# Second attention: values held as weights in 32-column tiles, probabilities normalised on GpSimd, output written transposed

## Chip, core and metric

The kernel runs on one core of one Trainium2 chip. The metric is the device time of one launch in microseconds (us), a median over several runs. The engines are named as the profile names them: PE is TensorE (PEld its weight loads), DVE is VectorE, ACT is ScalarE, POOL is GpSimd and SP is SyncE, which issues loads.

## What is computed

64 sequences of 64 tokens with 128 features, all in 32-bit floats: a cross-attention layer with 16 heads of 64 features and a gated feed-forward branch, then a self-attention layer with 16 heads of only 8 features, then a mixture of 8 experts with one expert per token.

```python
# first layer (xattn), on x and ctx, heads of 64 features, one K and V for all heads
sim = einsum('bhid,bjd->bhij', q, k); attn = softmax(sim, axis=-1)
out = einsum('bhij,bjd->bhid', attn, v) ... @ Wo
out = out + silu(gate) * h @ Wff2
# second layer (ffn), 16 heads of D = 8 features
hn = layernorm(x, ln1_g, ln1_b)
q = hn @ wq + bq;  k = hn @ wk + bk;  v = hn @ wv + bv
attn = softmax(einsum('bhqd,bhkd->bhqk', q, k) / sqrt(D), axis=-1)
o = einsum('bhqk,bhkd->bhqd', attn, v)
x = x + (o @ wo + bo)
hn2 = layernorm(x, ln2_g, ln2_b); idx = argmax(hn2 @ gate_w + gate_b)
return x + expert[idx](hn2)
```

"The second attention" below is the `softmax ... einsum ... @ wo` of the second layer.

## The kernel before

The 4096 tokens are cut into 8 groups of 512 (four tiles of 128 tokens, a tile being two sequences). The work is a software pipeline over groups: one step runs the first attention of group g together with the second attention of group g-1. The first step has only the first attention, the next seven have both (step 1, five turns of a hardware loop, and the last), and a drain step has only the second attention of the last group. After that tokens are sorted by expert and 39 blocks of 128 rows go through the experts.

Each engine has its own instruction list, written out by hand, and runs it strictly in that order; semaphores tie the lists together. Nothing reorders the work, so the place of each call in `body(s)` of each engine is what decides. Within a step there is a loop over the four tiles p. For tile p of a step with both attentions the lists read:

- PE: scores of the first attention (`scores1(p)`); at p = 0 also the projections k2, q2, v2; two feed-forward products (`fg`, `fh`); transposes of the second attention's probabilities of the tile before (`turn_probs("2", p-1)`); `scores2(p)`; `values1(p-1)`; `values2(p-1)`; `turn_probs("1", p)`. After the loop: the feed-forward part of the output, `turn_probs("2", 3)`, `values1(3)`, `values2(3)`, and the output products, with the transposes "O" and the product "P" of the second attention among them, then the transposes X, G and C of rows for what follows.
- DVE: row maximum and subtraction for the first attention (L852, L853), the gate (`gated`, L917, L922), row sum and reciprocal of the first attention (L857, L858), maximum and subtraction for the second attention (again L852, L853), and `out2(p-1)` (L905 to L911), which divides the second attention's output by its row sums.
- ACT: `tanh`, exponential of the first attention (L721), copies of transposed probabilities (L636, L637), copies of the first attention's output (`out1`, L644), exponential of the second attention (L734).
- POOL: `spread` (L543), which lays the keys of the second attention out per head with a mask, two instructions a tile, and `normalise` (L551), which divides the first attention's probabilities by their sum.

In `values2` (L1164) the transposed probabilities pT2 of two heads are the weights (128x128) and the values are the moving operand. A block of ones beside the values gives the row sums for nothing, so the second attention's probabilities are used without being normalised; each product is 108 columns wide (three pairs of heads, 36 columns each) although only the columns of its own pair count. The output stands as rows, has to be transposed ("O", L1302) and copied to o2T (L752) before it is multiplied by wo2 ("P", L1308).

Two PSUM banks, `shared0` and `shared1`, are used in turn for all products other than scores and transposes (`psum_uses`, L51). SP issues the loads at the start in one queue (L443 to L470): first group, weights, and then the rest of x and of the context, 28 tiles each.

## Time and profile before

| | |
|---|---|
| median of 3 runs | 764.57 us (763.14 to 765.95) |
| span of the profiled execution | 766.6 us |
| mean granted TensorE clock | 0.954 |
| PE busy | 672.7 us (88%), 4583 instructions |
| PEld busy | 463.7 us (60%) |
| DVE busy | 504.7 us (66%) |
| ACT busy | 390.3 us (51%) |
| POOL busy | 320.1 us (42%) |

The page gives no time for the profiled execution other than its span, which is 2.0 us above the median. The sections of the page over the span (40 slices of 19 us, digits are tenths busy) show where the engines are full:

```profile
PE   2598999999999999999999999997999577349995
DVE  4183688488848884886687669755775644527774
ACT  4354556365635654566446544654454122048882
POOL 5022174136334543544265315531453172217775
PEclk9989999999999999999999999999999888559998
```

PE is busy nine tenths or more from the fourth slice to the 31st, which are the steps with both attentions. Its clock stands near full there and falls in the drain step, slices 32 to 36. The chain that ended last names the engines in these shares:

```profile
PE 52%; issue 18%; POOL 13%; DVE 7%; DMA 4%; ACT 3%; SPq 1%; POOLq 0%; DVEq 0%; ACTq 0%
```

"issue" is time in which an engine waited for nothing that the profile shows. A matrix product in 32-bit floats appears as two MATMUL instructions and two weight loads, a transpose as one. A merged row of the timeline such as "x16" gives the time from the first start to the last end.

### The profile page before, as it was taken

How to read it: one execution, taken by the hardware profiler on the slowest of the kernel's cores; microseconds unless marked ns; L12 is line 12 of the kernel's file. 1: busy time of each engine (PE TensorE's matmuls, PEld its weight loads, DVE VectorE, ACT ScalarE, POOL GpSimd, SP SyncE). 2: the span in 40 equal slices, each digit the busy share in tenths (PEclk: the TensorE clock that was granted, in tenths of full speed). 3: DMA queues.
4: the chain of work that ended last, by engine and by line, in shares of the span. 5: the costliest groups of instructions: out<-in, count | busy, mean ns of one | idle time of the engine just before them, and what ended most of it. 6: DMA issues, size and time to landing. Idle time of an engine off the chain costs nothing.

```text
span 766.6 us, 14131 instructions
## 1 busy us (share of the span) xinstructions
PE 672.7 (88%) x4583; PEld 463.7 (60%) x4583; DVE 504.7 (66%) x1421; ACT 390.3 (51%) x632; POOL 320.1 (42%) x278
## 2 busy tenths in 40 slices
PE   2598999999999999999999999997999577349995
PEld 1364566566656665666566666755666236249995
DVE  4183688488848884886687669755775644527774
ACT  4354556365635654566446544654454122048882
POOL 5022174136334543544265315531453172217775
PEclk9989999999999999999999999999999888559998
DMA  5900000000000000000000000022000000143331
GB/s 149 317 7 0 1 1 1 1 1 1 2 28 0 0 0 27 0 0 4 24 0 0 21 7 0 0 62 90 1 2 28 0 1 27 35 99 101 98 97 34
DMA packets 17248, 24.32 MB, mean 32 GB/s; under 512 B 3119, under 2 KB 12596, under 8 KB 17216
## 3 DMA queue, kind: packets, MB, share of 16 engines
q1 hardware_dynamic: 13856, 17.06, 7.6%
q0 software_dynamic: 2784, 6.32, 2.5%
q10 hardware_dynamic: 576, 0.53, 0.3%
q8 instruction: 18, 0.29, 0.2%
q14 instruction: 14, 0.11, 0.1%
HBM read 16.40 MB, written 7.95 MB: 32 GB/s over the span
## 4 chain that ended last, share of the span: by engine, by line
PE 52%; issue 18%; POOL 13%; DVE 7%; DMA 4%; ACT 3%; SPq 1%; POOLq 0%; DVEq 0%; ACTq 0%
PE shared L1108 25%; PE score L1108 19%; PE transposed L1154 6%; POOL kspread L543 3%; DMA expert_all<-in_ctx 3%; POOL sorted_in L559 2%; POOL rstd_next L499 2%; POOL prob L551 2%; POOL rstd_rows L499 2%; DVE stat_next L808 1%; PE shared L1104 1%; DMA sorted_in<-filling 1%; PE transposed L1334 1%; DVE next_at L944 1%; DVE sum L857 0%
## 5 line engine op out<-in xcount | busy, mean ns | idle before, releaser
L543 POOL TENSOR_TENSOR kspread<-k2T,head_mask 128x1024 f32<-128x1024 f32 x64 | 120.3, 1903 | 12.7 <-ACT k2T L716 12.7
L551 POOL TENSOR_TENSOR prob<-prob,inv 128x1024 f32<-128x1024 f32 x32 | 60.8, 1901 | 130.3 <-DVE inv L858 130.3
L852 DVE TENSOR_REDUCE max<-score 128x16 f32<-128x1024 f32 x64 | 77.0, 1203 | 37.8 <-PE score L1108 36.2
L499 POOL TENSOR_TENSOR rstd_rows<-var_rows,minus_half 128x4 f32<-128x4 f32 x24 | 24.4, 1017 | 146.0 <-DVE var_rows L815 146.0
L853 DVE TENSOR_TENSOR prob<-score,max 128x1024 f32<-128x1024 f32 x64 | 78.4, 1225 | 2.2
L1108 PEld LDWEIGHTS shared<-v2block,pT 128*128 128x128 f32 x512 | 61.3, 196 | 25.7 <-ACT oT L644 14.9
L1154 PE MATMUL transposed<-ident,prob 128*128 128x128 f32 x512 | 67.6, 276 | 4.5 <-POOL prob L551 4.5
L1154 PEld LDWEIGHTS transposed<-ident,prob 128*128 128x128 f32 x512 | 59.3, 143 | 19.2 <-issue 11.6
L1108 PE MATMUL shared<-v2block,pT 128*128 128x108 f32 x512 | 66.4, 282 | 4.1 <-ACT pT L637 4.1
L636 ACT COPY pT<-transposed 128x512 f32<-128x512 f32 x64 | 37.0, 578 | 64.7 <-PE transposed L1154 64.4
L1108 PE MATMUL score<-kspread,q2T 128*64 128x512 f32 x256 | 62.0, 605 | 3.8 <-POOL kspread L543 3.3
L1108 PE MATMUL shared<-pT,vblock 128*128 128x512 f32 x128 | 62.8, 613 | 2.3 <-ACT pT L637 2.3
L1108 PE MATMUL score<-kblock,qT 128*64 128x128 f32 x1024 | 64.1, 279 | 0.0
L1108 PEld LDWEIGHTS score<-kblock,qT 128*64 128x64 f32 x1024 | 56.4, 139 | 6.0 <-issue 6.0
L1108 PE MATMUL score<-oT,wo_s 128*128 128x512 f32 x128 | 58.8, 594 | 0.8 <-ACT oT L644 0.8
L499 POOL TENSOR_TENSOR rstd_next<-var_next,minus_half 128x8 f32<-128x8 f32 (+1 forms) x16 | 21.2, 1326 | 84.8 <-DVE var_next L815 58.0
L644 ACT COPY oT<-shared 128x512 f32<-128x512 f32 x64 | 37.6, 587 | 31.2 <-PE shared L1108 31.2
L734 ACT ACTIVATE prob<-prob 128x1024 f32<-128x1024 f32 x32 | 33.9, 1060 | 33.8 <-DVE prob L853 33.8
L704 ACT COPY qT<-shared 128x512 f32<-128x512 f32 x64 | 37.5, 586 | 17.6 <-PE shared L1108 14.6
L721 ACT ACTIVATE prob<-prob 128x1024 f32<-128x1024 f32 x32 | 33.8, 1056 | 24.3 <-DVE prob L853 24.3
L905 DVE RECIPROCAL inv<-shared 64x16 f32<-64x16 f32 x64 | 16.3, 255 | 44.9 <-PE shared L1108 44.5
L559 POOL DMA_INDIRECT sorted_in<-rows_out,position_i x32 | 31.7, 991 | 32.3 <-DVE position_i L948 24.1
(175 smaller groups left out, 1344.7 us busy)
## 6 DMA issues: line engine op xcount, KB each, us to landing
qT<-sorted_in SPq DMA_DIRECT2D x39, 128.5 KB
expert_all<-in_experts SPq DMA_DIRECT2D x2, 2312.0 KB, 10.1
sorted_in<-filling SPq DMA_DIRECT2D x5, 128.5 KB, 6.0
out_x<-qT,token_i POOLq DMA_INDIRECT x39, 2.4
sorted_in<-filling ACTq DMA_DIRECT2D x4, 128.5 KB, 4.8
kspread<-in_wq SPq DMA_DIRECT2D x1, 512.0 KB, 3.8
kspread<-in_wff SPq DMA_DIRECT2D x1, 512.0 KB, 4.7
wo_s<-in_wo SPq DMA_DIRECT2D x1, 512.0 KB, 6.1
```

Source lines behind the costliest of these rows:

```text
L499: nc.gpsimd.tensor_tensor(rstd[which][:, 0:n], var[which][:, 0:n], minus_half[:, 0:n], ALU.pow).then_inc(done, 1)
L543: ins = nc.gpsimd.tensor_tensor(kspread[:, p % 2, b], k2T[:, None, at:at + SEQ].to_broadcast([P, HEADS, SEQ]), head_mask[:, :, None].to_br ...
L551: nc.gpsimd.tensor_tensor(prob[:], prob[:], inv1[:, p % 2, :, None].to_broadcast([P, HEADS, SEQ]), ALU.mult).then_inc(prob1_ready, 1)
L559: nc.gpsimd.indirect_dma_start(out=sorted_in, out_offset=bass.IndirectOffsetOnAxis(ap=position_i[:, t:t + 1], axis=0), in_=rows_out[:, t, ...
L636: nc.scalar.copy(to[:, 0:HP // 2, :], transposed[:, 0:HP // 2, :])
L644: nc.scalar.copy(oT[:, :, at:at + SEQ], bank[:].rearrange("p (h i) -> p h i", h=HP)))
L704: free(s, f"Q{h}", nc.scalar.copy(qT[:, h, :], take(s, f"Q{h}")[:]))
L734: nc.scalar.activation(prob[:], prob[:], ACT.Exp, scale=SCALE2).then_inc(exp2_done, 1)
L852: step(nc.vector.reduce_max(mx, score[:], AX_X))
L853: nc.vector.tensor_tensor(prob[:], score[:], mx[:, :, None].to_broadcast([P, HEADS, SEQ]), ALU.subtract).then_inc(free_sem, 1)
L1108: return nc.tensor.matmul(to, lhsT, rhs, start=start, stop=stop)
L1154: last = nc.tensor.transpose(transposed[:, h, :], prob[:, 2 * h:2 * h + 2, :], ident[:])
```

## The change

1. Values as weights. `v2block` is laid out so that two heads of one sequence give a block of 128 rows (two times 64 keys) and 32 columns (two heads of 8 features, the other 16 columns zero). `values2` now issues 16 products a tile instead of 8, each with such a block as weights and 64 columns of pT2 moving, into one of four strips of 32 PSUM rows. The output comes out with features on rows and tokens on columns, so the transposes "O" and their copy are gone.
2. The row sums no longer come with the product. DVE sums the exponentials of the second attention (`invert_sum`, which was there for the first attention) straight behind its subtraction, and POOL multiplies the probabilities by the reciprocal (`normalise2`). The transposes wait for `prob2_ready` and no longer for `exp2_done`.
3. `out2` moves from DVE to ACT and becomes one copy of 128x256 out of PSUM, placed ahead of the exponential of the second attention.
4. `wo2` is stored in two halves with zero rows between, and "P" becomes 8 products (two accumulated for each tile) in place of 4. It is loaded in four pieces, after the constants are ready, where it was one load before that.
5. `yT` shares a buffer with `tanh_g`, and `hnT` with a half of `o2T`. `psum_uses` loses the entry "O", so the banks of what follows it swap.

The core of the diff:

```diff
-        v2block = sb("v2block", [P, GB, HP + PAIRS - 1, 2, D2 + 1])
+        v2block = sb("v2block", [P, GB, HP, VW // D2, D2])
@@ SP: loads at the start
-            for to, of in ((wq2_s, wq2), (wk2_s, wk2), (wv2_s, wv2), (wo2_s, wo2)):
+            for to, of in ((wq2_s, wq2), (wk2_s, wk2), (wv2_s, wv2)):
                 sp.dma_start(to[:], of).then_inc(weights_in, 16)
             sp.wait_ge(const_ready, 1)
             sp.dma_start(gw_s[:, 0:EXPERTS], gate_w).then_inc(weights_in, 16)
+            wo2_pairs = wo2.rearrange("(a q r) n -> q r a n", a=2, q=QUADS)
+            for q in range(QUADS):
+                sp.dma_start(wo2_s[q * VW:q * VW + 2 * D2], wo2_pairs[q]).then_inc(weights_in, 16)
@@ POOL
+            nc.gpsimd.memset(wo2_s[:], 0.0)
             step(nc.gpsimd.memset(below[:], 1.0))
-            for c in range(2):
-                step(nc.gpsimd.memset(v2block[c * SEQ:(c + 1) * SEQ, :, 0:HP, c, D2:D2 + 1], 1.0))
+            def normalise2(s, p):
+                prob = buffers(s, "2", p)[1]
+                pool.wait_ge(inv2_ready, s.item2(p) + 1)
+                nc.gpsimd.tensor_tensor(prob[:], prob[:], inv2[:, p % 2, :, None].to_broadcast([P, HEADS, SEQ]),
+                                        ALU.mult).then_inc(prob2_ready, 1)
                 for p in range(TILES):
-                    if s.attn1:
+                    if s.attn2 and s.attn1 and p:
+                        normalise2(s, p - 1)
+                    if s.attn1 and not (s.attn2 and p):
                         normalise(s, p)
                     if s.attn2 and p + 1 < TILES:
                         if p:
                             pool.wait_ge(score2_full, s.item2(p - 1) + 1)
                         spread(s, p + 1)
+                    if s.attn1 and s.attn2 and p:
+                        normalise(s, p)
+                    if s.attn2 and not s.attn1:
+                        normalise2(s, p)
+                if s.attn1 and s.attn2:
+                    normalise2(s, TILES - 1)
@@ ACT
+            def out2(s, p):
+                bank = take(s, f"o2{p}")
+                free(s, f"o2{p}", nc.scalar.copy(o2T[:, :, p, :], bank[:, 0:2 * P].rearrange("p (a t) -> p a t", a=2)))
                     if s.attn1 and p:
                         out1(s, p - 1)
+                    if s.attn1 and s.attn2 and p:
+                        out2(s, p - 1)
+                    if s.attn2 and not s.attn1 and p > 1:
+                        out2(s, p - 2)
                     if s.attn2:
                         act.wait_ge(score2_free, s.item2(p) + 1)
@@ DVE
                         less_max(score, max2[:, p % 2], prob, score2_free)
-                        if s.attn1 and p:
-                            out2(s, p - 1)
-                        if not s.attn1 and p > 1:
-                            out2(s, p - 2)
+                        dve.wait_ge(exp2_done, s.item2(p) + 1)
+                        invert_sum(prob, sum2, inv2[:, p % 2], inv2_ready)
@@ PE
-                ready, item = (prob1_ready, s.item1(p)) if which == "1" else (exp2_done, s.item2(p))
+                ready, item = (prob1_ready, s.item1(p)) if which == "1" else (prob2_ready, s.item2(p))
-                own = PER_TILE * 2 * (D2 + 1)
-                for h in range(HP):
-                    last = mm(bank[:, h * own:(h + PAIRS) * own], pT2[:, h, :],
-                              v2block[:, PER_TILE * p:PER_TILE * (p + 1), h:h + PAIRS].rearrange(
-                                  "p b h c d -> p h b (c d)"))
+                for a in range(2):
+                    for b in range(PER_TILE):
+                        for q in range(QUADS):
+                            h = QUADS * a + q
+                            last = mm(bank[q * VW:(q + 1) * VW, a * P + b * SEQ:a * P + (b + 1) * SEQ],
+                                      v2block[:, PER_TILE * p + b, h].rearrange("p c d -> p (c d)"),
+                                      pT2[:, h, b * SEQ:(b + 1) * SEQ])
                 if s.attn2:
                     wait_read(pe, s, f"o2{TILES - 1}")
-                    done(s, "O", turn(claim(s, "O"), o2))
-                w_part(range(FC + 2, FC + 3))
-                if s.attn2:
-                    wait_read(pe, s, "O")
                     bank = claim(s, "P")
                     for t in range(TILES):
-                        last = mm(bank[:, t * P:(t + 1) * P], o2T[:, t * P:(t + 1) * P], wo2_s[:])
+                        for a in range(2):
+                            last = mm(bank[:, t * P:(t + 1) * P], o2T[:, a, t, :], wo2_s[:, a, :], start=(a == 0),
+                                      stop=(a == 1))
```

How the lists of the engines move is seen in the loop body of a step with both attentions. On POOL, tiles 0 and 1 before (register instructions and second halves of pairs left out; kspread is the spread keys, prob1 and prob2 the probabilities of the first and second attention, inv1 and inv2 their reciprocal sums):

```order
L543 TENSOR_TENSOR kspread<-k2T,head_mask 128x1024 [waits bank_free0]
...
L551 TENSOR_TENSOR prob1<-prob1,inv1 128x1024 [waits inv1_ready]
L543 TENSOR_TENSOR kspread<-k2T,head_mask 128x1024 x2
...
L551 TENSOR_TENSOR prob1<-prob1,inv1 128x1024 [waits inv1_ready]
...
L543 TENSOR_TENSOR kspread<-k2T,head_mask 128x1024 [waits score2_full]
```

and now:

```order
L548 TENSOR_TENSOR kspread<-k2T,head_mask 128x1024 [waits bank_free0]
...
L556 TENSOR_TENSOR prob1<-prob1,inv1 128x1024 [waits inv1_ready]
L548 TENSOR_TENSOR kspread<-k2T,head_mask 128x1024 x2
...
L562 TENSOR_TENSOR prob2<-prob2,inv2 128x1024 [waits inv2_ready]
L548 TENSOR_TENSOR kspread<-k2T,head_mask 128x1024 [waits score2_full]
...
L556 TENSOR_TENSOR prob1<-prob1,inv1 128x1024 [waits inv1_ready]
```

A third kind of instruction, the normalisation of prob2 of the tile before, now stands ahead of the spread keys of the next tile; and from tile 1 on the normalisation of prob1 stands behind those keys, where it stood ahead of them.

On DVE, tile 1 of the same step before, from the subtraction of the first attention's maximum on (score1 and score2 are the scores in PSUM, o2 the rows of the second attention's output):

```order
L853 TENSOR_TENSOR prob1<-score1,max1 128x1024 [waits dve_done]
L917 SCALAR_TENSOR_TENSOR tanh_g<-tanh_g,shared0 128x512 [waits tanh_done]
L922 TENSOR_TENSOR ffT<-tanh_g,shared1 128x512 [waits bank_full1]
L857 TENSOR_REDUCE sum1<-prob1 128x16 [waits exp1_done]
L858 RECIPROCAL inv1<-sum1 128x16 [waits dve_done]
L852 TENSOR_REDUCE max2<-score2 128x16 [waits score2_full]
L853 TENSOR_TENSOR prob2<-score2,max2 128x1024 [waits dve_done]
L905 RECIPROCAL inv2<-shared0 64x16 [waits bank_full0]
L909 TENSOR_TENSOR o2<-shared0,inv2 64x128 [waits dve_done]
L852 TENSOR_REDUCE max1<-score1 128x16 [waits score1_full]
```

and now:

```order
L882 TENSOR_TENSOR prob1<-score1,max1 128x1024 [waits dve_done]
L928 SCALAR_TENSOR_TENSOR tanh_g<-tanh_g,shared0 128x512 [waits tanh_done]
L933 TENSOR_TENSOR ffT<-tanh_g,shared1 128x512 [waits bank_full1,bank_free0]
L886 TENSOR_REDUCE sum1<-prob1 128x16 [waits exp1_done]
L887 RECIPROCAL inv1<-sum1 128x16 [waits dve_done]
L881 TENSOR_REDUCE max2<-score2 128x16 [waits score2_full]
L882 TENSOR_TENSOR prob2<-score2,max2 128x1024 [waits dve_done]
L886 TENSOR_REDUCE sum2<-prob2 128x16 [waits exp2_done]
L887 RECIPROCAL inv2<-sum2 128x16 [waits dve_done]
L881 TENSOR_REDUCE max1<-score1 128x16 [waits score1_full]
```

The four small instructions of out2 are replaced by a full-size sum and a small reciprocal, and the sum waits for ACT's exponential with nothing between the subtraction and it. On ACT, the same tile before and now (pT1 and pT2 are the transposed probabilities, oT and o2T the outputs of the two attentions):

```order
L721 ACTIVATE prob1<-prob1 128x1024 [waits score1_free]
L636 COPY pT2<-transposed 128x512 [waits tr_full]
L644 COPY oT<-shared0 128x8x64 [waits bank_full0]
L644 COPY oT<-shared1 128x8x64 [waits bank_full1]
L734 ACTIVATE prob2<-prob2 128x1024 [waits score2_free]
```

```order
L744 ACTIVATE prob1<-prob1 128x1024 [waits score1_free]
L655 COPY pT2<-transposed 128x512 [waits tr_full]
L663 COPY oT<-shared0 128x8x64 [waits bank_full0]
L663 COPY oT<-shared1 128x8x64 [waits bank_full1]
L667 COPY o2T<-shared0 128x2x128 [waits bank_full0]
L761 ACTIVATE prob2<-prob2 128x1024 [waits score2_free]
```

The new copy waits for `values2` of the tile before, and the exponential of the second attention is queued behind it.

## Rows read from the trace of the kernel before

**Rows 1.** Windows: stretch, its us, busy us (instructions) of PE, PEld, DVE, ACT, POOL, clock.

```profile
339.98:350.86 10.88, 10.88 (x84) 7.55 (x83) 8.52 (x13) 7.46 (x13) 5.62 (x3) 1.00 0.00 0
```

**Rows 2.** Timeline, an inner tile: start us, us, engine, line, names, count [idle before].

```profile
348.50 1.23 DVE L852 TENSOR_REDUCE max<-score 128x16 f32<-128x1024 f32 x1 [1.63 <-PE score L1108]
...
350.86 1.94 PE L1108 MATMUL score<-kspread,q2T 128*64 128x512 f32 x8
...
352.31 1.21 DVE L857 TENSOR_REDUCE sum<-prob 128x16 f32<-128x1024 f32 x1
...
353.73 1.16 DVE L852 TENSOR_REDUCE max<-score 128x16 f32<-128x1024 f32 x1
...
353.89 1.90 POOL L551 TENSOR_TENSOR prob<-prob,inv 128x1024 f32<-128x1024 f32 x1 [5.24 <-DVE inv L858]
...
354.55 2.02 PE L1108 MATMUL shared<-v2block,pT 128*128 128x108 f32 x16
...
354.92 1.23 DVE L853 TENSOR_TENSOR prob<-score,max 128x1024 f32<-128x1024 f32 x1
356.18 1.06 ACT L734 ACTIVATE prob<-prob 128x1024 f32<-128x1024 f32 x1 [0.85 <-DVE prob L853]
...
356.40 1.03 PE L1154 MATMUL transposed<-ident,prob 128*128 128x128 f32 x8
...
357.47 0.59 ACT L636 COPY pT<-transposed 128x512 f32<-128x512 f32 x1 [0.23 <-PE transposed L1154]
...
357.95 0.59 ACT L637 COPY pT<-transposed 128x512 f32<-128x512 f32 x1
```

**Rows 3.** Timeline, V projection: weight tiles of 64 columns, 64 columns moving.

```profile
378.31 1.15 PE L1108 MATMUL shared<-wv_s,cnT 128*64 128x64 f32 x32
```

**Rows 4.** Timeline, tile 0 into tile 1 of the same step.

```profile
323.55 3.76 POOL L543 TENSOR_TENSOR kspread<-k2T,head_mask 128x1024 f32<-128x1024 f32 x2
...
323.74 1.23 DVE L852 TENSOR_REDUCE max<-score 128x16 f32<-128x1024 f32 x1
...
326.25 1.06 ACT L734 ACTIVATE prob<-prob 128x1024 f32<-128x1024 f32 x1 [0.32 <-DVE prob L853]
...
328.15 1.04 PE L1154 MATMUL transposed<-ident,prob 128*128 128x128 f32 x8
...
329.12 1.94 PE L1108 MATMUL score<-kspread,q2T 128*64 128x512 f32 x8
```

**Rows 5.** Timeline, PE, end of the same step.

```profile
360.71 1.04 PE L1154 MATMUL transposed<-ident,prob 128*128 128x128 f32 x8
...
367.00 0.60 PE L1104 MATMUL shared<-ident,o 128*128 128x128 f32 x4
...
367.44 1.02 PE L1108 MATMUL score<-oT,wo_s 128*128 128x512 f32 x2
...
368.30 1.14 PE L1108 MATMUL shared<-wo_s,q2T 128*128 128x128 f32 x8
...
369.27 4.46 PE L1108 MATMUL score<-oT,wo_s 128*128 128x512 f32 x10
```

**Rows 6.** Timeline, SP at the start of the launch.

```profile
14.46 0.43 SPq L462 DMA_DIRECT2D gb_s<-in_gate_b  x1
```

**Rows 7.** The chain of waits at the start: start us, us, what.

```profile
16.41 17.64 DMA expert_all<-in_ctx
```

**Rows 8.** Timeline of the drain step, POOL.

```profile
616.67 14.91 POOL L543 TENSOR_TENSOR kspread<-k2T,head_mask 128x1024 f32<-128x1024 f32 x8 [6.13 <-ACT k2T L716]
```

**Rows 9.** Timeline of the drain step, PE.

```profile
606.95 0.49 PE L1108 MATMUL score<-chosen_wide,below 128*128 128x128 f32 x2 [3.72 <-DVE chosen_wide L937]
...
611.81 1.11 PE L1104 MATMUL shared<-ident,hn 128*128 128x128 f32 x4 [4.15 <-DVE hn L829]
...
645.55 3.64 PE L1108 MATMUL shared<-v2block,pT 128*128 128x108 f32 x16 [1.16 <-ACT pT L637]
```

**Rows 10.** Timeline of the drain step, DVE.

```profile
653.38 0.69 DVE L1018 TENSOR_TENSOR z<-z,shared 128x512 f32<-128x512 f32 x1 [3.00 <-PE shared L1108]
```

47 lines of the change are left out of this document (17 added, 30 removed).

## The prediction, made before the changed kernel ran

> **What bounds the kernel now.** I read the section of 40 slices first: PE is full from the fourth slice to the 31st at nearly full clock, so seven steps with both attentions make most of the time. The windows of one inner tile say it exactly [rows 1]: in 10.88 us PE is busy for 10.88, DVE for 8.52, ACT for 7.46, POOL for 5.62. PE is the bound, but DVE has only 2.4 us to spare. The page's chain of waits agrees (PE 52%). Then I read the timeline of one inner tile in full [rows 2], to have the start of each instruction relative to the second attention's scores, `scores2`, whose start I call 0 (350.86). The values of the second attention start at 3.69 (354.55) and the next transposes at 5.54 (356.40), so PE spends 1.85 us a tile on what the change makes cheaper. The same timeline says how far DVE, ACT and POOL run behind PE, and that decides here, since the change puts a sum and a multiplication between the exponential and the transposes that PE needs before its next `scores2`.
>
> The page gives the profiled execution no time but its span of 766.6 us, 2.0 above the median of 764.57. I work out the difference on the trace and add it to the median.
>
> **The values product.** A tile now has 16 products (32 MATMUL instructions) with 32 weight columns and 64 moving ones; the trace has none like them. The nearest row has weight tiles of 64 columns and the same 64 moving: 32 instructions in 1.15 us, 36 ns each, of which about 0.06 is the tail of the last [rows 3]. Half as many weight columns and twice as many tiles side by side could at best halve that, 18 ns; at worst nothing is gained on today's 1.85 us, 57 ns each. I take 34 ns, 1.1 us, and 0.1 for going into the narrower tiles: 1.2 us in place of 1.85.
>
> The Trainium skill (TensorEngine Tiling (Array Packing), Performance Considerations) advises just this swap with column tiling where few columns move. TensorE: Matmul & The Clock Gate (Part 1) adds a floor of about 25 ns from start to start, which would make it 0.9 us with the 0.1 for going in, and the total some 8 us less by the same sum (0.3 in each of two loops, the last transposes and the last values of seven steps); the 36 ns of the row stay above it.
>
> **The new path in an inner tile.** PE, DVE, ACT and POOL now form a loop from one `scores2` to the next [rows 2]:
>
> - `values2` starts at 3.69 and ends at 4.9. The copy of its output, now on ACT and ahead of the exponential, starts at 4.95. Two 128x512 copies start 0.48 apart (357.47, 357.95); for 128x256 I take 0.3 (0.24 to 0.48). So as far as ACT's queue goes, the exponential starts at e = 5.25 (today 356.18, 5.32, when DVE's subtraction is done).
> - From there: exponential 1.06, hand-over 0.05, sum to POOL's start 1.58 (352.31 to 353.89, reciprocal included), normalisation 1.90, hand-over 0.13, transposes to the next `scores2` 0.97. Together 5.69.
>
> The exponential also needs DVE's subtraction, so DVE's own loop is worked out too. From the start of a sum to the next maximum it takes 1.42 (352.31 to 353.73), and from the first attention's maximum to the second's 5.23 (348.50 to 353.73), since `out2` is gone. Sum of the second attention at e + 1.11, first maximum at e + 2.53, second maximum at e + 7.76 = 13.01. That is 2.07 after the next `scores2` at 10.94, and just where its scores are full (1.94 later). The subtraction is done at 2.07 + 1.19 + 1.26 = 4.52 (353.73, 354.92, 356.18), before 5.25, so ACT's queue decides and DVE keeps pace with nothing to spare.
>
> The loop takes 5.25 + 5.69 = 10.94 us against 10.88: PE's work falls to 10.88 - 0.65 = 10.23, and all that it saves goes into a wait of 0.7 us ahead of the transposes of prob2. POOL itself has time: its three parts are 7.56 us. Its order (normalise prob2, spread, normalise prob1) gives prob1 at 4.6 (e + 4.59 for prob2, less one loop, then 3.76 and 1.90), before PE needs it at 4.9. Cost: 2 inner tiles a step, 0.1 us together. At 18 ns the loop is 10.4, at 57 ns 11.7.
>
> **From tile 0 to tile 1.** Here PE waits for the first time, because tile 0 has no values to multiply between `scores2` and the transposes [rows 4]. The exponential ends at 327.31; then 0.05, 1.58, 1.90 and 0.13 put the transposes at 330.97, today 328.15: 2.82 us lost. POOL is free (its spread ends at 327.31) and nothing else is late. PE has nothing to put in: its list is strict and the scores and feed-forward products of tile 1 stand ahead. DVE reaches tile 1's first maximum at 327.36 + 1.42 = 328.78, today 326.76, and keeps its distance to PE from there. From below: if the sum cost nothing, POOL's 2.03 less the 0.84 by which PE is behind the exponential would still be lost, 1.2 us. From above: if DVE's sum came behind tile 1's maximum and subtraction, 2.5 more, but the list rules that out.
>
> The Trainium skill (GPSIMD Engine Reference, Engine selection) speaks against this part: elementwise work on two tensors belongs on VectorE, GpSimd is about twice as slow. The rows agree in direction: 1.90 on POOL against 1.23 for DVE's subtraction of the same size.
>
> **End of a step** [rows 5]. The last transposes wait as well: at e + 4.72 = 9.97 after `scores2`, today 9.85 (360.71), +0.12. Behind them PE has 12.86 us to the transposes X. Of these `values2` gives back 0.65, "O" with its copy 0.44 (367.00 to 367.44), and "P" doubles, 0.97 more (368.30 to 369.27): -0.12. Moving P earlier by one output chunk helps nobody, since PE fills the gap anyhow. DVE's statistics for the next rows and POOL's scatter stand behind the new sum and normalisation and may hold the transposes G back a little, for which I put 0.1. The swapped banks and shared buffers cost nothing: each is read well before it is claimed.
>
> Per step: 2.82 + 0.12 + 0.12 - 0.12 + 0.1 = 3.0 us, seven steps 21 us. With 18 ns it is 0.9 a step (the inner tiles give back 0.9, the end 1.0), with 57 ns 5.8.
>
> **Start.** SP's queue gets three loads more ahead of the big ones for x and the context, and the moved one: four of 0.43 + 0.05 us [rows 6], 1.9 in all. The queue waits for POOL's constants, which lose two small memsets and gain one. The context's landing, 17.64 us after its issue at 16.41, is in the chain of waits [rows 7]: I take +1.5 us. Bounds: 0 if the transfer hides it, 2 if each costs in full.
>
> **Drain.** POOL spreads keys for 14.91 us without a pause [rows 8] and PE waits for them. Now normalisations stand between the spreads: ahead of the last spread stand two of 1.90, and POOL first waits 3.6 us for the first (scores from 620.5, then 1.99, 2.45, 1.11 and 1.58 make 627.6; two spreads end at 624.1). So the last spread ends at 631.58 + 7.4 = 639.0. The last `scores2` starts there and the last transposes, behind 1.99, 2.45, 1.11, 1.58 and 2.03, at 648.3. Then copies of 1.1, `values2`, a short copy and a doubled "P" at a low clock (today 3.64 us for `values2` there [rows 9]): the addition to z comes at 654 to 657.5, today 653.38 [rows 10]. I take +3.
>
> **Sum.** 21 + 1.5 + 3 = 25.5 us; 764.6 + 25.5 = 790 us.
>
> **Rivals.**
>
> 1. The values product gains nothing (57 ns). For it: each product has its own weights, so loads double in number. Against it: 36 ns in [rows 3], where loads are as many. 7 x 5.8 + 1.5 + 3 = 45: 810 us.
> 2. It gains twice as much (18 ns), the exponential starts at 4.7: 7 x 0.9 + 4.5 = 11: 776 us.
> 3. The faster end: PE's saved work counts and the sum and normalisation hide behind PE's other work. Place: the transposes of the second attention in tile 1; it decides whether prob2 is normalised before PE has finished its feed-forward products at 328.15. Then four tiles save 0.65 each, the end adds 0.5: -2.1 a step, 7 x 2.1 = 15 less, 4.5 more: 754 us. Against it: the exponential alone ends at 327.31, leaving 0.84 us for 3.66 us of work.
> 4. The clock falls. PE idles 2.8 us in each tile 1. In the drain it idles 3.72 and 4.15 us and the four transposes behind take 1.11 us, against 0.60 for "O" at full clock [rows 5, 9]. If the shorter gap does the same, some 3 us of products a step take twice as long: 7 x 3 = 21 more, 811 us. No gap of this length in the trace decides it.
> 5. That the change doesn't do what it says: the four strips might not run side by side. That is rival 1 in its price.
>
> **How the numbers follow.** Forecast (25 to 40 ns) 0.60, rival 1 (with 5) 0.13, rival 2 0.15, rival 3 0.04, rival 4 0.08. Range of the forecast alone 783 to 798. The whole range, 776 to 808, takes in rival 2 and most of the way to 1 and 4. About 0.5%, 3.8 us, is what a measurement can tell from no change. Faster is rival 3: 0.04. Slower is the rest, 0.93, with 0.03 kept for no change, the stretch between rivals 2 and 3.
>
> **What would show it.** In the profile after: PE idle before the second attention's transposes released by POOL's prob, about 2.8 us in tile 1 and 0.7 in the later ones; `values2` at 1.1 to 1.2 us a tile; ACT's second exponential starting behind the o2T copy, not behind DVE; a tile of 10.9 us; a step longer by 3; the context landing at 35.5. It is wrong if tile 1 starts its transposes near 328 on the same scale, if `values2` takes under 0.8 or over 1.6, or if the clock row shows low values in the middle slices.

## The result and the profile after

The changed kernel takes 789.08 us (median of 4 runs, 785.61 to 791.58) against 763.89 us (median of 4) for the kernel before: a ratio of 1.032, 95% interval 1.030 to 1.034. In a later series the same kernel took 796.08 us against 767.80, ratio 1.038 (1.034 to 1.043). The span of its first profiled execution is 783.8 us, the shortest of its series, and of the second (called "repeat" below) 793.3 us; before it was 766.6.

I cut the three spans at the first `scores2` of each step (us; the difference from before in brackets):

| part | before | after | after, repeat |
|---|---|---|---|
| start, up to the first `scores2` | 99.45 | 97.47 (-2.0) | 100.92 (+1.5) |
| seven steps with both attentions | 521.13 | 535.50 (+14.4) | 541.86 (+20.7) |
| drain and the rest | 146.02 | 150.83 (+4.8) | 150.52 (+4.5) |

The page of the profile after, its busy times, two of the 40-slice rows and the chain:

```profile
PE 653.5 (83%) x5127; PEld 427.9 (55%) x5127; DVE 523.5 (67%) x1357; ACT 393.2 (50%) x656; POOL 380.7 (49%) x309
...
PE   2698989998999899899989998997899566439995
...
PEclk9999999999999999999999999998999777559998
...
PE 28%; POOL 27%; issue 23%; DVE 11%; ACT 5%; DMA 4%; SPq 1%; POOLq 0%; DVEq 0%; ACTq 0%
...
L1160 PE MATMUL transposed<-ident,prob 128*128 128x128 f32 x512 | 72.3, 286 | 40.5 <-POOL prob L562 34.3
L886 DVE TENSOR_REDUCE sum<-prob 128x16 f32<-128x1024 f32 x64 | 77.9, 1217 | 39.9 <-ACT prob L761 39.7
```

PE does 19 us less work than before and its digits have eights and sevens where only nines stood. In the chain POOL rose from 13% to 27% and PE fell from 52% to 28%: the new normalisation on POOL (L562) ends 34.3 us of the waits ahead of the transposes. DVE stands still for 39.7 us ahead of its sums, waiting for the exponential: it issues the second attention's sum right behind the subtraction, and nothing can pass it.

An inner tile, the timeline after (start, duration, then the instruction; it answers to [rows 2], and its `scores2` starts at 334.16):

```profile
337.94 0.65 PE L1114 MATMUL shared<-pT,v2block 128*32 128x64 f32 x32
...
338.64 1.09 PE L1160 MATMUL transposed<-ident,prob 128*128 128x128 f32 x8
338.66 0.37 ACT L667 COPY o2T<-shared 128x256 f32<-128x256 f32 x1
338.93 1.06 ACT L761 ACTIVATE prob<-prob 128x1024 f32<-128x1024 f32 x1
...
340.02 1.22 DVE L886 TENSOR_REDUCE sum<-prob 128x16 f32<-128x1024 f32 x1 [1.40 <-ACT prob L761]
...
341.61 1.90 POOL L562 TENSOR_TENSOR prob<-prob,inv 128x1024 f32<-128x1024 f32 x1 [3.02 <-DVE inv L887]
...
343.64 1.09 PE L1160 MATMUL transposed<-ident,prob 128*128 128x128 f32 x8 [0.41 <-POOL prob L562]
...
344.66 0.65 PE L1114 MATMUL score<-kspread,q2T 128*64 128x512 f32 x2
```

The last row is cut at the edge of the view; only two of its eight MATMULs are in it. This is the forecast loop, link by link: values, copy, exponential, sum, normalisation, transposes, next `scores2`. The values take 0.70 from start to start and the tile 10.50 us, against 10.88 before.

From tile 0 to tile 1 (answers to [rows 4]), first the step from 323.38, then the next one, which starts at 398.97:

```profile
331.11 1.90 POOL L562 TENSOR_TENSOR prob<-prob,inv 128x1024 f32<-128x1024 f32 x1 [1.62 <-DVE inv L887]
...
333.14 1.09 PE L1160 MATMUL transposed<-ident,prob 128*128 128x128 f32 x8 [2.64 <-POOL prob L562]
...
334.16 1.94 PE L1114 MATMUL score<-kspread,q2T 128*64 128x512 f32 x8
...
408.74 1.09 PE L1160 MATMUL transposed<-ident,prob 128*128 128x128 f32 x8 [2.65 <-POOL prob L562]
409.76 3.59 PE L1114 MATMUL score<-kspread,q2T 128*64 128x512 f32 x8
```

and the windows around it (PE, PEld, DVE, ACT, POOL busy, then the granted clock):

```profile
323.38:334.16 10.78, 7.55 (x63) 4.97 (x63) 9.29 (x13) 3.49 (x5) 8.67 (x5) 1.00 0.00 0
...
401.32:408.57 7.25, 4.59 (x46) 3.63 (x46) 5.90 (x7) 2.73 (x4) 5.63 (x5) 1.00 0.00 0
408.57:414.00 5.43, 5.26 (x18) 2.04 (x19) 3.68 (x6) 2.02 (x3) 5.43 (x4) 0.69 0.00 0
```

PE idles 2.64 us in tile 1 and `scores2` comes 10.78 us after that of tile 0, against 7.93. In the next step the gap is as long, but behind it the granted clock is 0.69 over the window: part of it runs at 1.2 GHz, and the same eight MATMULs take 3.59 us in place of 1.94. That tile is 12.15 us long, 1.65 more than its neighbours. This profile has two such tiles in seven steps: this one and one in the last step, where the idle is 2.14 us and the transposes behind it are slow already (1.97 us in place of 1.09, `scores2` 2.66). The repeat has four (3.52, 3.68, 3.68, 2.73), and where the clock was lower already in the transposes the step is up to 3.3 us longer than an undisturbed one (78.74 against 75.4).

### The profile page after: what moved, and what is told of

It is laid out like the page before. It is cut to its first block, busy times and chain, and to the rows that moved or that the text cites. A ratio compares the mean times of both kernels' runs of the same rounds, so it can differ in the third digit from the quotient of the medians.

```text
span 783.8 us, 15055 instructions
## 1 busy us (share of the span) xinstructions
PE 653.5 (83%) x5127; PEld 427.9 (55%) x5127; DVE 523.5 (67%) x1357; ACT 393.2 (50%) x656; POOL 380.7 (49%) x309
## 4 chain that ended last, share of the span: by engine, by line
PE 28%; POOL 27%; issue 23%; DVE 11%; ACT 5%; DMA 4%; SPq 1%; POOLq 0%; DVEq 0%; ACTq 0%
PE shared L1114 13%; PE score L1114 11%; POOL kspread L548 10%; POOL prob L562 6%; POOL prob L556 4%; DVE sum L886 3%; POOL sorted_in L570 3%; PE transposed L1160 3%; DMA expert_all<-in_ctx 2%; POOL rstd_next L505 2%; ACT prob L761 2%; POOL rstd_rows L505 2%; DVE stat_next L837 1%; PE shared L1110 1%; DMA sorted_in<-filling 1%
## 5 line engine op out<-in xcount | busy, mean ns | idle before, releaser
L1160 PE MATMUL transposed<-ident,prob 128*128 128x128 f32 x512 | 72.3, 286 | 40.5 <-POOL prob L562 34.3
L886 DVE TENSOR_REDUCE sum<-prob 128x16 f32<-128x1024 f32 x64 | 77.9, 1217 | 39.9 <-ACT prob L761 39.7
L562 POOL TENSOR_TENSOR prob<-prob,inv 128x1024 f32<-128x1024 f32 x32 | 60.9, 1902 | 88.2 <-DVE inv L887 88.2
L1160 PEld LDWEIGHTS transposed<-ident,prob 128*128 128x128 f32 x512 | 57.2, 145 | 67.0 <-issue 38.9
L556 POOL TENSOR_TENSOR prob<-prob,inv 128x1024 f32<-128x1024 f32 x32 | 60.8, 1901 | 47.5 <-DVE inv L887 47.5
L1114 PE MATMUL score<-kspread,q2T 128*64 128x512 f32 x256 | 65.8, 636 | 4.9 <-POOL kspread L548 4.4
L628 POOL DMA_INDIRECT out_x<-qT,token_i x39 | 38.7, 992 | 11.5 <-issue 11.5
```

What stands on the lines that cost most here:

```text
L556: nc.gpsimd.tensor_tensor(prob[:], prob[:], inv1[:, p % 2, :, None].to_broadcast([P, HEADS, SEQ]), ALU.mult).then_inc(prob1_ready, 1)
L562: nc.gpsimd.tensor_tensor(prob[:], prob[:], inv2[:, p % 2, :, None].to_broadcast([P, HEADS, SEQ]), ALU.mult).then_inc(prob2_ready, 1)
L628: nc.gpsimd.indirect_dma_start(out=out, out_offset=bass.IndirectOffsetOnAxis(ap=token_i[:, slot, a:a + 1], axis=0), in_=y_rows[slot][:, a, ...
L886: step(nc.vector.reduce_sum(sm[:], prob[:], AX_X))
L1114: return nc.tensor.matmul(to, lhsT, rhs, start=start, stop=stop)
L1160: last = nc.tensor.transpose(transposed[:, h, :], prob[:, 2 * h:2 * h + 2, :], ident[:])
```

## The experiments

Each was timed in three rounds beside the kernel before; the ratio is to that kernel. "s2(n)" is the first `scores2` of tile n, and three distances s2(0) to s2(3) and a step are given from the steps without a fallen clock.

**The same kernel again.** No edit; it asks how far the first profile stands for the kernel.

> The changed kernel once more, for a second profile. The first profile was of the shortest of four runs (783.8 us of span, mean clock 0.947; the others 785.9 to 789.8 at 0.938 to 0.940). Theory C: this profile has more low-clock scores2 behind the gap in tile 1 than two, 1.65 us each, and they make up the difference in span. Rival: the steps are alike and the difference lies at the start (landing of the context 14.2 us after its issue in the first profile, 17.6 in the kernel before) or in the experts.

Measured: 796.08 us, ratio 1.038, span 793.3. The distances 10.80, 10.50, 10.50 are those of the first profile, and the undisturbed step of 75.91 is near its 75.41 to 75.73. The context lands 17.68 us after its issue, not 14.17, and the clock falls in four steps. So both the theory and its rival hold in part: 6.4 us of the difference in span lie in the steps and 3.5 at the start. The first profile was of the shortest run of its series, and the median holds more low clock than it showed.

**No normalisation.** POOL's `normalise2` is gone and the transposes follow the exponential. Sum, copy and narrow products stay.

```diff
-                    if s.attn2 and s.attn1 and p:
-                        normalise2(s, p - 1)
-                if s.attn1 and s.attn2:
-                    normalise2(s, TILES - 1)
-                ... if which == "1" else (prob2_ready, s.item2(p))
+                ... if which == "1" else (exp2_done, s.item2(p))
```

> The changed kernel with POOL's multiplication of the second attention's probabilities left out; PE's transposes wait for ACT's exponential again. DVE's sum and reciprocal stay where they are, behind the wait for that exponential. Left out: the second attention is not normalised. Theory A (the path exponential, sum, multiplication ahead of the transposes is what costs; DVE comes next, with a loop of about 10.2 us a tile because it waits for the exponential): tile 0 to tile 1 back at about 7.9 us from scores2 to scores2 (10.8 in the changed kernel), a step 1 to 1.5 us shorter, the drain 8 us shorter, 770 to 775 us. Rival (POOL's wait is the only price and PE bounds the rest): PE's loop of 9.7 us a tile shows, 750 to 757 us. Rival (the narrow weight tiles or the clock cost the time): 785 or more.

Measured: 767.21 us, ratio 1.0012 (0.9997 to 1.0027), 3 us below the range of theory A and 10 above that of the rival; distances 7.93, 12.23, 10.38, step 74.04. The step is 1.4 us shorter than in the changed kernel, as theory A had it, but the second distance is not its 10.2. The 2.85 us of tile 1 are gone, so they came from the path through POOL. But the kernel is no faster than before, though PE has less work: the loss has moved to the next tile. The timeline of tile 1 there:

```profile
328.63 1.22 DVE L880 TENSOR_REDUCE sum<-prob 128x16 f32<-128x1024 f32 x1 [1.13 <-ACT prob L755]
...
330.05 1.16 DVE L875 TENSOR_REDUCE max<-score 128x16 f32<-128x1024 f32 x1
...
335.28 1.90 POOL L556 TENSOR_TENSOR prob<-prob,inv 128x1024 f32<-128x1024 f32 x1 [2.95 <-DVE inv L881]
...
337.24 1.09 PE L1154 MATMUL transposed<-ident,prob 128*128 128x128 f32 x8 [1.52 <-POOL prob L556]
```

`scores1` was full at 328.0, but DVE reaches its maximum only at 330.05, behind the second attention's sum, which waited 1.13 us for the exponential. From there the first attention is late until PE waits 1.52 us for prob1. In the changed kernel the same delay of DVE lies behind PE's own wait of 2.64.

**The kernel before with the sum and the normalisation.** The old values product, with what stands ahead of it in the changed kernel.

```diff
+            def normalise2(s, p): ...
+                        dve.wait_ge(exp2_done, s.item2(p) + 1)
+                        invert_sum(prob, sum2, inv3[:, p % 2], inv2_ready)
-                ... if which == "1" else (exp2_done, s.item2(p))
+                ... if which == "1" else (prob2_ready, s.item2(p))
```

> The kernel before with only the sum on DVE and the multiplication on POOL put ahead of the transposes (in the places of the changed kernel), the old product with 128-column weights, the old output on DVE and the transposes O and the product P as before. Theory A: tile 0 to tile 1 loses 2.8 us, the inner tiles are bound by DVE, which now has both the sum with its wait and out2, at about 11.4 us (10.87 before), the end of a step 0.5, the drain 6: 7 x 4.4 + 6 = 37, about 801 us. Rival (the path is hidden and the time of the changed kernel comes from its other parts): 764 to 770 us. With the changed kernel at 789, the rest of the change, alone, is then worth about 12 us less time beside this path.

Measured: 809.8 us, ratio 1.056 (1.052 to 1.061); distances 10.75, 10.87, 11.07, undisturbed step 77.98, and the clock falls in five of seven steps. The first distance is the changed kernel's, so the 2.85 us belong to this part alone. The part costs 43 us by itself, where 37 was expected; four of the five steps in which the clock falls are 1.0 to 1.6 us longer than the undisturbed one. The rest of the change (the cheaper values, their output by columns and its copy moved from DVE to ACT) gives back 14 to 19 of the 43 (0.056 less 0.038 or 0.032, of 767).

**The copy behind the exponential.** ACT's `out2` moves from ahead of the second exponential to behind it.

```diff
-                    if s.attn1 and s.attn2 and p:
-                        out2(s, p - 1)
                         nc.scalar.activation(prob[:], prob[:], ACT.Exp, scale=SCALE2).then_inc(exp2_done, 1)
+                    if s.attn1 and s.attn2 and p:
+                        out2(s, p - 1)
```

> The changed kernel with ACT's copy of the second attention's output behind the second exponential and not ahead of it. The changed kernel's exponential starts 4.77 us after scores2, behind the copy; DVE's subtraction would allow 4.5. Theory A: the loop of an inner tile goes from 10.50 to about 10.25, a step 0.6 us shorter, 784 to 786 us. Rival (the copy holds nothing up that counts): 789, no difference.

Measured: 788.4 us, ratio 1.028 (1.025 to 1.031), against 1.032 and 1.038 for the changed kernel; distances 10.80, 10.23, 10.71. The first inner tile gains the 0.27 us of the copy, the second gives 0.2 of it back:

```profile
355.41 1.06 ACT L759 ACTIVATE prob<-prob 128x1024 f32<-128x1024 f32 x1 [0.50 <-DVE prob L882]
```

With the copy out of the way the exponential waits for DVE's subtraction. ACT's queue sets the loop as forecast, but DVE's stands right behind it. The undisturbed steps, 75.09 to 75.26 us, are some 0.3 shorter, half of the 0.6 expected, and the ratios are too close to show it.

**The gap filled.** Sixteen transposes of the identity, into the bank that the next transposes overwrite, stand in PE's list ahead of the waiting ones of tile 1.

```diff
+                    if s.attn2 and p == 1 and not alone:
+                        pe.wait_ge(tr_free, tr_index(s, "2", 0))
+                        for i in range(2 * HP):
+                            nc.tensor.transpose(transposed[:, i % HP, :], ident[:], ident[:])
                     if s.attn2 and p and not alone:
                         turn_probs("2", s, p - 1)
```

> The changed kernel with 16 transposes of the identity, which nothing reads, in PE's gap of 2.65 us in tile 1, some 1.9 us of work. In the changed kernel's trace the clock fell behind this gap in two of seven steps and the following scores2 took 3.6 instead of 1.9 us, 1.65 us each. Theory C (the gap lets the clock fall, in a number of steps that differs from run to run): no low clock in the steps any more, 2 to 5 such events gone, 781 to 786 us, with less spread between runs. Rival (the falls come from something else, as in the last steps of the kernel before): same as the changed kernel, 789; if the transposes come late, up to 1 us a step more.

Measured: 783.35 us (783.21 to 785.32), ratio 1.022 (1.020 to 1.025). The distances stay 10.72, 10.50, 10.50, so useless work gains nothing on the path. But in the seven steps no `scores2` takes more than 1.94 us (in the drain one still takes 3.68). The transposes of tile 1 and the `scores2` behind them, in the step from 402.14:

```profile
411.85 1.09 PE L1160 MATMUL transposed<-ident,prob 128*128 128x128 f32 x8 [0.83 <-POOL prob L562]
...
412.87 1.94 PE L1114 MATMUL score<-kspread,q2T 128*64 128x512 f32 x8
```

The idle ahead of these transposes is the cause of the fallen clock in the steps, and it costs 1.0% to 1.6% of the kernel by the difference of ratios (1.022 against 1.032 and 1.038). The seven steps take 530.84 us here, 9.7 more than before; of the 14.4 and 20.7 of the two profiles of the changed kernel, 4.7 and 11.0 are thus the clock's.

**Sums by a product.** A way out: nothing stands ahead of the transposes. A block of ones gives the sums as 4 more products a tile, into the other half of the same bank, and DVE divides the output in place of the probabilities.

```diff
+                for q in range(QUADS):
+                    last = mm(bank[q * VW:(q + 1) * VW, 2 * P:4 * P], ones2[:].rearrange("p c d -> p (c d)"),
+                              pT2[:, q::QUADS, :])
@@ DVE, in place of the second invert_sum and of ACT's copy
+                step(nc.vector.reciprocal(inv_s[:, p % 2], bank[:, 2 * P:4 * P]...))
+                nc.vector.tensor_tensor(o2T[:, :, p, :], bank[:, 0:2 * P]..., inv_s[:, p % 2], ALU.mult)
```

> The changed kernel's product with 32-column weight tiles, but the row sums come from a second product on PE (weights of ones in 32-column tiles, 256 columns moving, four products a tile of tokens), and DVE divides at its output: reciprocal of 128x256 and multiplication of 128x256, where the kernel before has out2. No sum and no multiplication ahead of the transposes, which wait for the exponential as in the kernel before. Theory A: PE bounds again; the values take 0.65 and the sums about 0.45 us a tile against 1.85 before, four tiles a step 3.0 less, the end of a step about as long as before (O gone, P doubled), so some 2.5 to 3 us a step less than the kernel before: 743 to 750 us. Rival (something else of the change, the narrow tiles, the doubled P, or the loads at the start, costs too): 755 to 765 us.

Measured: 760.18 us, ratio 0.989 (0.987 to 0.992), the first kernel that beats both. Distances 7.94, 10.29, 10.38, step 72.54. The time is that of the rival, 755 to 765, and the step is 1.3 us shorter than before where theory A had 2.5 to 3. In its timeline of an inner tile the sums cost PE almost as much as the values, and the reciprocal of 256 columns costs DVE 1.75 us:

```profile
341.30 0.65 PE L1111 MATMUL shared<-pT,v2block 128*32 128x64 f32 x32
...
341.77 0.61 PE L1111 MATMUL shared<-pT,ones 128*32 128x256 f32 x8
...
342.72 1.75 DVE L912 RECIPROCAL inv_s<-shared 128x256 f32<-128x256 f32 x1
```

PE is busy for 10.26 of 10.38 us there, yet the weight loads of the transposes wait for POOL's prob1. Two things stand near 10.3, and the next runs separate them.

**The normalisation on DVE.** `normalise2` moves from POOL to DVE, right behind the sum.

```diff
-                        invert_sum(prob, sum2, inv2[:, p % 2], inv2_ready)
+                        step(nc.vector.reduce_sum(sum2[:], prob[:], AX_X))
+                        step(nc.vector.reciprocal(inv2[:, p % 2], sum2[:]))
+                        nc.vector.tensor_tensor(prob[:], prob[:], inv2..., ALU.mult).then_inc(prob2_ready, 1)
```

> The changed kernel with the multiplication of the second attention's probabilities on DVE, right behind its reciprocal, and not on POOL. The path is shorter by 0.67 us and a hand-over. Theory A (DVE has nothing to spare): tile 0 to tile 1 gains 0.8, but DVE's loop grows by 1.25 to about 11.4 us against 10.50, so a step is about 1.2 us longer, 795 to 799 us. Rival (what the choice of GpSimd costs is the slow multiplication itself): 0.8 us less in each of four tiles, 765 to 770 us.

Measured: 814.27 us, ratio 1.060 (1.057 to 1.063); inner tiles 11.48 to 11.51 us. The window of one, and then the timeline of DVE in it:

```profile
363.73:375.24 11.51, 9.95 (x100) 6.23 (x99) 10.07 (x12) 7.62 (x14) 1.90 (x1) 1.00 0.00 0
```

```profile
371.26 1.22 DVE L1008 TENSOR_REDUCE sum<-prob 128x16 f32<-128x1024 f32 x1 [1.12 <-ACT prob L755]
...
372.80 1.23 DVE L1010 TENSOR_TENSOR prob<-prob,inv 128x1024 f32<-128x1024 f32 x1
```

DVE works 10.07 us of the tile and stands 1.1 more behind the exponential: it is the bound, as theory A had it. But the time is far above its 795 to 799 us. The clock falls in six of the seven steps; and behind the fourth `scores2` a step is 2.3 us longer even where the clock stays full (45.95 us to the next step's first one, against 43.67 in the repeat), because PE waits 1.51 us ahead of the last transposes and 2.07 ahead of the transposes G, against 0.59 and 0.61. The multiplication itself is faster there, 1.23 us against 1.90, a factor of 1.5, and the kernel is 18 us slower for it against the repeat, which ran in the same series. The Trainium skill (GPSIMD Engine Reference, Engine selection) puts elementwise work on two tensors on VectorE. The single instruction bears that out here, the kernel does not: the engine with time to spare was the better place.

**No second sum, and then the scores first.** Two kernels that isolate what bounds the inner tile. The first takes the "no normalisation" kernel and drops the second sum too. The second adds the scores of the next tile ahead of the transposes of prob1.

```diff
@@ first: DVE
-                        dve.wait_ge(exp2_done, s.item2(p) + 1)
-                        invert_sum(prob, sum2, inv2[:, p % 2], inv2_ready)
@@ second: PE (scores1(s, p) at the loop's head only for p == 0), and a wait of DVE's subtraction
+                        if p + 1 < TILES:
+                            scores1(s, p + 1)
                         turn_probs("1", s, p)
+                if turned is not None:
+                    dve.wait_ge(tr_full, turned)
```

> e1_no_wait_norm without the second attention's sum on VectorE, so its probabilities are neither summed nor normalised; that part of the computation is left out. It asks what a step costs when the new weights are kept and nothing stands between the exponential and the transposes. Theory L (a loop of the first attention is the next bound, just below TensorE's work: transposes of prob1, scores of the next tile, maximum, subtraction, exponential, sum, normalisation on GpSimd, transposes: 1.02 + 1.97 + 0.05 + 2.51 + 1.30 + 1.49 + 1.97 = about 10.3 to 10.4): tiles 7.93, 10.38, 10.38, a step near 72, about 755 to 757 us. Rival P (TensorE's own work is the bound, 10.88 less 1.20 for the cheaper values): inner tiles 9.7, a step of 70.5, about 745 us.

> e9_no_second_sum (same part left out) with the next tile's first scores issued ahead of the transposes of prob1 on TensorE, and a wait of VectorE's subtraction for those transposes. Theory L: this opens the loop, the inner tiles fall to TensorE's own 9.7 us and the time to about 746 us. Rival: what holds the inner tile at 10.38 is VectorE's or ScalarE's queue, then the tiles stay at 10.3 to 10.4 and the time at about 755.

Measured: 741.95 us, ratio 0.968 (0.965 to 0.972), distances 7.92, 10.30, 10.38, step 71.5; and 734.82 us, ratio 0.957 (0.955 to 0.960), distances 7.92, 9.56, 9.56, step 70.83. The totals are 13 and 11 us below what theory L gave, and the first is even near its rival's 745. The distances decide, and they are those of theory L: 10.38 with the loop, 9.56 with the loop open. What theory L had too dear lies outside the inner tiles: without the second sum a step is 71.5 and not 72, the sixth one is 6.8 us shorter than before (71.39 against 78.17) and the drain with all behind it 7.5 shorter. The windows of an inner tile, first without the second sum, then with the scores first:

```profile
333.92:344.30 10.38, 9.82 (x100) 6.22 (x99) 7.41 (x9) 7.72 (x14) 1.90 (x1) 1.00 0.00 0
```

```profile
331.01:340.56 9.55, 9.55 (x99) 6.12 (x98) 7.51 (x8) 7.59 (x16) 1.90 (x1) 1.00 0.00 0
```

In the first of them PE waits 0.56 us ahead of the transposes of prob1, for POOL's prob. So 0.5 us under PE's 10.88 there stood a second loop all the time, which no wait of the kernel before showed: transposes of prob1, scores of the next tile, maximum, subtraction, exponential, sum, normalisation on POOL. Here the values save 1.2 us of PE's work a tile and the tile gains 0.5. With it open PE is busy for all of 9.55.

These two runs settle the step's end as well. "No normalisation" keeps DVE's second sum and "no second sum" drops it too; the statistics of z and the transposes G in each, in the same step:

```profile
297.74 0.87 DVE L831 BATCH_NORM_STATS2 stat_rows<-z 128x6 f32<-128x128 f32 x4 [1.61 <-DMA sorted_in<-rows_out,position_i]
...
301.71 0.65 PE L1104 MATMUL shared<-ident,rows_out 128*128 128x128 f32 x4 [0.71 <-DVE rows_out L852]
```

```profile
290.13 0.87 DVE L831 BATCH_NORM_STATS2 stat_rows<-z 128x6 f32<-128x128 f32 x4
...
294.71 0.60 PE L1102 MATMUL shared<-ident,rows_out 128*128 128x128 f32 x4
```

With the sum the statistics wait 1.61 us for the transfer of POOL's scatter, and PE waits for them; without it both waits are gone. That the sum delays the scatter by way of DVE's positions, which stand behind it in DVE's list, is argued from the order.

**The loads late, and the best of both.** "Sums by a product" with the four loads of `wo2` behind those of x and the context; then with the scores first too.

```diff
             sp.dma_start(x_s[:, TILES:, :], xv[:, TILES:, :]).then_inc(rows_in, 16)
             sp.dma_start(c_s[:, TILES:, :], cv[:, TILES:, :]).then_inc(rows_in, 16)
+            wo2_pairs = wo2.rearrange("(a q r) n -> q r a n", a=2, q=QUADS)
+            for q in range(QUADS):
+                sp.dma_start(wo2_s[q * VW:q * VW + 2 * D2], wo2_pairs[q]).then_inc(weights_in, 16)
```

> e5_sums_by_product with the four loads of wo2 behind the loads of x and the context in SP's queue. If the start term of the prediction is right, the context lands 1.9 us earlier and the total falls by 1.5 to 1.9 us against e5 (ratio 0.9894): 0.987. If another thing sets the start, 0.9894 stays.

> e8_sums_late_loads with the next tile's first scores ahead of the transposes of prob1, as in e11. Here TensorE itself has 10.26 us of work in the inner tile of 10.38, so theory L expects only 0.12 in each of two tiles, 0.24 a step, 1.7 us in all: ratio about 0.985. If VectorE, which has 9.5 us of work in such a tile, is pushed late by its new wait for the transposes, it is slower than e8.

Measured: 758.61 us, ratio 0.988 (0.986 to 0.991), and 757.50 us, ratio 0.987 (0.984 to 0.990). The order of the three ratios (0.989, 0.988, 0.987) is as expected, but the steps between them are inside their intervals; the traces tell them apart. The context's transfer in the chain of the "sums by a product" kernel, then of the one with the late loads:

```profile
18.45 17.68 DMA expert_all<-in_ctx
```

```profile
16.74 17.68 DMA expert_all<-in_ctx
```

It is issued 1.71 us earlier and the first `scores2` comes at 99.85 in place of 101.58. With the scores first the inner tiles are 9.99 and 10.16 and PE is busy throughout, but the undisturbed step is 72.74 against 72.54: the inner tiles gain 0.5 us and the rest of the step gives back 0.7. No run shows which wait takes it.

## Why the prediction came out as it did

The forecast was 790 us; the medians over the two series are 25.2 and 28.3 us above before, where 25.5 was forecast. That the total held is partly luck, because two errors offset each other: with the gap filled, and so no fallen clock in the steps, the kernel is 16.7 us above before, 9 less than the forecast. By its steps:

- **The values product: mis-sized.** I took 34 ns a MATMUL and 1.2 us a tile; it is 32 in 0.65 us, about 20 ns, and 0.70 from start to start. That is rival 2's value, given 0.15, and under the 0.8 that the prediction itself had named as a sign that it is wrong. Half as many weight columns and twice as many strips together about halved the row's 36 ns [rows 3]; no run takes the two apart. The exponential starts at e = 4.77 (338.93 less 334.16), rival 2's 4.7. With it the inner tile is 10.50 against rival 2's 10.4, and the wait of PE 0.41, not 0.7. The floor of about 25 ns that I had drawn from the Trainium skill (TensorE: Matmul & The Clock Gate, Part 1) does not hold for these products. The Trainium skill (TensorE: Matmul & The Clock Gate, Part 3) has packed tiles start only some 4 ns apart; the measured 20 ns lies between the two.
- **The loop of an inner tile: right in its links.** From e to the next `scores2` I had 5.69; the trace has 344.66 less 338.93, 5.73. ACT's queue decides and DVE keeps pace with nothing to spare: the kernel with the copy behind the exponential shows the one (-0.27) and the other (+0.20 in the next tile).
- **Tile 0 to tile 1: right.** 2.82 forecast, 2.85 measured, PE idle 2.64 ahead of the transposes, released by POOL's prob. Taking the normalisation away removed it, adding it to the old kernel made it.
- **The end of a step: right in sum for the first half, mis-sized behind it.** From s2(3) to the transposes X it takes 21.72 us (355.17 to 376.89) against 22.71 before: 1.0 less, rival 2's end again. From X to the next step's `scores2` it takes 22.09 against 21.46, 0.63 more, of which I had 0.1. I had named the statistics and the scatter as late, but POOL's normalisation is not needed for it: the wait starts with DVE's sum. The rows of the changed kernel:

```profile
374.25 0.87 DVE L837 BATCH_NORM_STATS2 stat_rows<-z 128x6 f32<-128x128 f32 x4 [1.63 <-DMA sorted_in<-rows_out,position_i]
...
378.22 0.65 PE L1110 MATMUL shared<-ident,rows_out 128*128 128x128 f32 x4 [0.74 <-DVE rows_out L858]
```

- **The step: 1.7 us longer where the clock stays, not 3.0.** 2.85 - 0.75 - 1.0 + 0.63 = 1.7. Rival 2 had 0.9, without the 0.63. The first, the sixth and the last step differ: with the gap filled they are 0.7 and 2.8 us longer and 0.3 shorter than before.
- **The clock: rival 4, given 0.08, came in part.** It was priced at all seven steps; it came in two of seven in the first profile and in four of seven in the repeat, for 1.7 to 3.3 us each against the same step with the gap filled. I had written that no gap of this length in the trace decides it, and gave it a low chance. But the trace before has a gap of 3.04 us in its sixth step, and the clock falls behind it, to 0.70 over the next 3.2 us:

```profile
524.83 0.65 PE L1104 MATMUL shared<-ident,rows_out 128*128 128x128 f32 x4 [3.04 <-DVE rows_out L829]
```

```profile
524.80:528.00 3.20, 2.74 (x16) 2.51 (x16) 1.91 (x4) 1.45 (x2) 0.00 (x0) 0.70 0.00 0
```

  One row does not fix a chance, but it spoke for the rival. The seven steps of the repeat are 20.7 us longer, where the forecast had 21: 9.7 without the clock, by the kernel with the gap filled, and 11.0 by it. In an undisturbed step the values were 1.9 us too dear (0.85 in the inner tiles, 1.0 at the end) and the late statistics 0.5 too cheap; the clock, left out of the likeliest case, made up for the difference.
- **The start: right.** The context is issued at 17.88 (17.83 in the repeat), 1.47 later, and lands at 35.51 in the repeat, where 35.5 was forecast. In the first profile it landed at 32.05, 14.17 after its issue; every other profile here has 17.44 to 17.93, so that transfer is the exception.
- **The drain: at its upper end.** From the drain's first `scores2` the last one starts after 18.50 us (forecast 18.4) and the last transposes after 28.46 (forecast 27.7, before 21.90); the addition to z comes 36.83 us after, before 32.80: +4.0, where 3 was taken from a range of 0.6 to 4.1. So the transposes are 6.6 us late, mostly by the normalisations among the spreads (without them the drain's last `scores2` starts after 14.30 us, not 18.50), and 2.5 is won back behind them, by the values and the missing "O". The doubled "P" takes from that: 3.55 us at a low clock, before 1.57.

```profile
666.14 3.55 PE L1114 MATMUL shared<-wo_s,o2T 128*128 128x128 f32 x16 [0.49 <-ACT o2T L667]
...
669.80 0.69 DVE L1024 TENSOR_TENSOR z<-z,shared 128x512 f32<-128x512 f32 x1 [7.24 <-PE shared L1114]
```

Rival 3, the faster end, did not come, for the reason given against it. Rival 1 did not come.

## What to carry to other kernels

Before work is put between an exponential and the product that reads it, write down the loop from one tile's scores to the next through every engine, with PE's own work struck out: here it was 10.5 us a tile, and most of what the cheaper product saved went into it. Look in the same way for the second-longest loop, since it caps a gain even where no wait shows it; this kernel had one at 10.38 under a bound of 10.88. And price a new idle gap of TensorE twice, once as idle and once as slower products behind it.

## What the runs showed of the hardware

- Products with 32 weight columns in four strips of PSUM rows run at about 20 ns a MATMUL for 64 moving columns (32 in 0.65 us), with a new weight tile for each. For 256 moving columns 8 take 0.61 us, 76 ns each.
- An idle of 2.65 us of TensorE is followed by a granted clock of 0.69 over the next 5.4 us in one step, and the same idle by no fall in the next. The number of steps with a fall differs between two executions of the same program, two and four of seven. Filled with transposes that nobody reads, no step shows a fall.
- A reciprocal on DVE is dear by its length: 0.25 us for 16 elements a row, 1.75 us for 256 out of PSUM, where a multiplication of the same 256 takes 0.42.
- A scatter that is a little late seems to meet a large transfer. In the sixth step the load of the experts (2.3 MB) is issued while POOL scatters. In the kernel without the second sum, the fourth scatter instruction and that load stand like this:

```profile
500.82 0.96 POOL L570 DMA_INDIRECT sorted_in<-rows_out,position_i  x1 [0.30 <-issue]
502.14 0.37 SPq L475 DMA_DIRECT2D expert_all<-in_experts  x1
```

  The scatter is ahead and the step takes 71.39 us. In the changed kernel the statistics of z wait for the scatter's transfer:

```profile
531.59 0.88 DVE L837 BATCH_NORM_STATS2 stat_rows<-z 128x6 f32<-128x128 f32 x4 [6.17 <-DMA sorted_in<-rows_out,position_i]
```

  That is 6.17 us, before 3.07, and the step takes 81.52 us (before 78.17). That the two transfers compete for the DMA engines is argued from these rows and not shown; no run moved the load alone.
